# Recurrent attention stage: narrower input shares and state products, one input share moved, other fillers

### Which function is being tuned?

```python
def step(h, x_t):                                   # h: 8 x 128, x_t: layernorm(x)[:, t]
    hid = broadcast_to(h[:, None, :], enc.shape)    # enc: 8 x 64 x 128
    score = tanh(concatenate([hid, enc], axis=2) @ W_att) @ V_att
    attn = softmax(score)
    context = einsum('bs,bsh->bh', attn, enc)
    gz, gr, gh = split(concatenate([x_t, context], axis=1) @ Wi + b, 3)
    rz, rr, rh = split(h @ Uh, 3)
    z, r = sigmoid(gz + rz), sigmoid(gr + rr)
    return z * h + (1 - z) * tanh(gh + r * rh)

x = x + outputs_of_all_steps
```

### What was edited?

All `input_part` products and the state products of gates 1 and 0 write 64 columns (8 x 8) and not 128; the state product of the candidate and the kept part of the query stay at 128. The input share of gate 2 (the candidate) moves from in front of the scores to behind the turning of the softmax weights, in the place of two fillers of 320 columns. Fillers: one of 512 columns is new in front of the scores; the one behind the state products has 384 columns and not 256; the one of 256 columns behind the next step's input share of gate 1 goes. (In `keep_busy(3, n)`, 3 is the bank, n the columns.)

```diff
@@ -1149,8 +1149,8 @@
                 def gx(gate, s):
                     return GX[:, gate, :, ds(group * STEPS_A_PASS + s, 1)].rearrange("p b a -> p (b a)")
 
-                def repeated(cols):
-                    return cols.unsqueeze(1).to_broadcast([P, P // B, B])
+                def repeated(cols, n=P):
+                    return cols.unsqueeze(1).to_broadcast([P, n // B, B])
 
                 @block.tensor
                 def _(pe):
@@ -1168,7 +1168,7 @@
                         last.then_inc(sig[ready], 1)
 
                     def input_part(gate, bank, s):
-                        pe.matmul(psum[:, bank, 0:P], cst["ident"][:], repeated(gx(gate, s)), start=True, stop=False)
+                        pe.matmul(psum[:, bank, 0:B * B], cst["ident"][:], repeated(gx(gate, s), B * B), start=True, stop=False)
 
                     def turn_part(i, bank, ready):
                         pe.matmul(psum[:, bank, 0:B], crows[:, i, :], shares[:], start=False, stop=True)\
@@ -1195,24 +1195,24 @@
                         if s >= 1:
                             pe.wait_ge(sig["tanh_z_ready"], s)
                         input_part(0, 4, s)
-                        if s >= 1:
-                            pe.wait_ge(sig["candidate_input_ready"], s)
-                        input_part(2, 6, s)
+                        keep_busy(3, 512)
                         for i in range(2):
                             pe.wait_ge(sig["tanh_ready"], 2 * s + i + 1)
                             for p in range(PAIRS):
                                 last = pe.matmul(psum[32 * p:32 * p + 32, 1, 0:C], vneg[:, i, :], th[:, i, p, :],
                                                  start=i == 0, stop=i == 1)
                         last.then_inc(sig["scores_ready"], 1)
-                        pe.matmul(psum[:, 5, 0:P], uh[:, 1, :], repeated(hs), start=False, stop=False)
-                        pe.matmul(psum[:, 4, 0:P], uh[:, 0, :], repeated(hs), start=False, stop=False)
-                        keep_busy(3, 256)
+                        pe.matmul(psum[:, 5, 0:B * B], uh[:, 1, :], repeated(hs, B * B), start=False, stop=False)
+                        pe.matmul(psum[:, 4, 0:B * B], uh[:, 0, :], repeated(hs, B * B), start=False, stop=False)
+                        keep_busy(3, 384)
 
                         pe.wait_ge(sig["exp_ready"], s + 1)
                         for i in range(2):
                             last = pe.matmul(psum[C * i:C * i + C, 2, 0:B], attn[:], pick[:, i, :], start=True, stop=True)
                         last.then_inc(sig["attn_turned"], 1)
-                        keep_busy(3, 320, 2)
+                        if s >= 1:
+                            pe.wait_ge(sig["candidate_input_ready"], s)
+                        input_part(2, 6, s)
                         pe.wait_ge(sig["attnT_ready"], s + 1)
                         context_part(1, 3, "context_r_ready")
                         context_part(2, 1, "context_h_ready")
```

### What did one profiled run look like?

How to read it: one execution, slowest core, us unless ns; L and a number is a source line. 1 busy time by engine, 2 the same in 40 slices (tenths; PEclk the granted TensorE clock), 3 DMA queues, 4 the chain that set the end, 5 groups by cost and what they waited for, 6 DMA issues and landing times. The chain is left out here.

```text
span 5430.3 us, 111244 instructions
## 1 busy us (share of the span) xinstructions
PE 4614.9 (85%) x45321; PEld 3101.4 (57%) x45321; DVE 2883.8 (53%) x9510; ACT 2083.1 (38%) x4120; POOL 574.5 (11%) x1302
## 2 busy tenths in 40 slices
PE   4479999999999965889898888998778988788784
PEld 2356777777777753555555555555434665465463
DVE  6634555555555534776667777666455223433333
ACT  2233333333333322656656656666433332222221
POOL 3301111111111122111111111111000000000000
PEclk7689999999999986999999999999888998788886
DMA  0010000000000012000000000000010000000000
GB/s 25 2 32 9 2 2 2 2 2 2 2 2 2 2 57 58 2 7 6 4 9 4 4 9 4 7 1 1 1 40 1 1 38 6 1 1 1 1 1 9
DMA packets 32271, 49.21 MB, mean 9 GB/s; under 512 B 8244, under 2 KB 23638, under 8 KB 31136
## 3 DMA queue, kind: packets, MB, share of 16 engines
q1 hardware_dynamic: 28448, 38.27, 2.2%
q10 hardware_dynamic: 2304, 2.11, 0.1%
q0 software_dynamic: 1024, 1.78, 0.1%
HBM read 37.72 MB, written 4.19 MB: 8 GB/s over the span
## 5 line engine op out<-in xcount | busy, mean ns | idle before, releaser
L2286 DVE TENSOR_REDUCE l_m<-psum 128x2 bf16<-128x512 f32 x768 | 503.4, 692 | 151.9 <-PE psum L1891 149.7
L1160 PE MATMUL psum<-g_still,ident_bf 128*128 128x256 bf16 (+3 forms) x1808 | 488.1, 295 | 1.5 <-PEq L58 1.5
L2162 ACT ACTIVATE l_probs<-psum,l_mcol 128x1024 f32<-128x1024 f32 x384 | 406.3, 1109 | 159.9 <-PE psum L1929 159.9
L1171 PE MATMUL psum<-g_gx,ident 128*128 128x128 f32 x1536 | 415.9, 389 | 0.0
L1891 PE MATMUL psum<-l_kb,l_qmb 32*128 32x256 bf16 x1536 | 295.4, 273 | 55.9 <-DVE l_m L2286 52.2
L1239 ACT ACTIVATE g_th<-g_pre 128x256 f32<-128x256 f32 x512 | 191.4, 417 | 316.4 <-DVE g_pre L1272 316.4
L1171 PEld LDWEIGHTS psum<-g_gx,ident 128*128 128x128 f32 x1536 | 279.4, 195 | 12.6
L1929 PE MATMUL psum<-l_qm,l_keys 32*128 32x256 f32 x3072 | 265.8, 419 | 13.3 <-issue 13.3
L2173 ACT COPY l_heads_out<-psum 128x256 f32<-128x256 f32 (+1 forms) x292 | 130.0, 445 | 371.5 <-PE psum L1955 189.2
L1272 DVE TENSOR_TENSOR g_pre<-g_encp,psum 128x256 f32<-128x256 f32 x512 | 192.6, 417 | 133.2 <-PE psum L1189 122.6
L1955 PE MATMUL psum<-l_probs,l_v 128*32 128x256 f32 x3072 | 222.4, 410 | 46.6 <-DVE l_o L2326 29.1
(11 more groups left out here) (564 smaller groups left out, 9734.4 us busy)
## 6 DMA issues: line engine op xcount, KB each, us to landing
s_w<-in_S_w SPq DMA_DIRECT2D x16, 256.0 KB, 5.3
f_w<-in_F_w SPq DMA_DIRECT2D x2, 2048.0 KB, 12.5
l_wf<-in_L_W SPq DMA_DIRECT2D x6, 576.0 KB, 3.8
l_w<-in_L_W SPq DMA_DIRECT2D x1, 3072.0 KB, 10.3
l_nw<-in_L_nw SPq DMA_DIRECT2D x1, 2304.0 KB, 8.0
l_wc<-in_L_W SPq DMA_DIRECT2D x6, 384.0 KB, 3.0
h_w<-in_H_W ACTq DMA_DIRECT2D x16, 129.0 KB, 3.1
h_w<-in_H_W SPq DMA_DIRECT2D x16, 129.0 KB, 3.0
```

The lines of the kernel that those rows point to most:

```text
L1160: pe.matmul(psum[:, bank, 0:cols], cst["ident_bf"][:], still[:, 0:cols], start=True, stop=True)
L1171: pe.matmul(psum[:, bank, 0:P], cst["ident"][:], repeated(gx(gate, s)), start=True, stop=False)
L2162: act.activation(probs[:, u % 2, chunk, :].rearrange("p (g n) -> p g n", g=GROUP), psum[:, 0:GROUP, S * chunk:S * chunk + S], ACT.Exp, bia ...
L2286: dve.tensor_reduce(place, psum[:, c.bank(("max", u, g)), 0:x.tiles * x.width] .rearrange("p (t k) -> p t k", t=x.tiles), AX.X, ALU.min)\
```

### How long did it take before?

| what | before |
|---|---|
| median of three runs | 5433.77 us |
| the profiled execution, its own time | 5432.08 us |
| its span in the profile | 5430.3 us |
| stretch of the recurrent steps in the span | 452 to 1960 us |
| PE (TensorE matmul) busy in the whole span | 85% |
| DVE (VectorE) busy in the whole span | 53% |
| ACT (ScalarE) busy in the whole span | 38% |

### What did the forecast say?

The bound was 256 serial recurrent steps, a chain over TensorE, VectorE and ScalarE, with TensorE late before the scores. 0.18 us less some 0.02 us, 0.16 x 256 = 41 us, gave 5393 us, range 5376 to 5422.

### Faster or slower?

New time over old: 0.9968, so close to no change.

The kernel after took 5412.91 us (median of 16 runs, 5403.83 to 5426.40), the kernel before 5428.58 us (median of 16 runs): ratio 0.9968, 95% interval 0.9960 to 0.9977. By the ratio that is 17 us less (12.5 to 21.7 by the interval); the two medians lie 15.7 us apart. The forecast was 41 us less. The profiled execution after has a span of 5416.9 us.

A forecast was written before the change was run, and what follows sets the result against it.

The forecast's parts named there:

- The front: Before the scores: TensorE free at about 1605.13, so the first half of the scores hides under the second tanh; 0.18 us a step.
- the price of the second half: Scores behind the second tanh: only the second half, 0.22 us, follows it, ending near 1605.73 and not 1605.91.
- The delay: Between the end of the second tanh at 1605.46 and the second half of the scores: a semaphore delay of 0.05 us.
- The moved input share: Before the context products: two passes with fp32 weight loads, 0.3 to 0.4 us, replace the 0.44 us filler; even.
- queue edges: Allowance in the sum over a step: some 0.02 us taken off the 0.18 us gain.
- The step's end: Before the kept part's product: filler and share go, but the query hangs on the new part; 0 to 0.03 us.
- The strongest way to the other side: Less TensorE work lowers the granted clock; at 0.90 a step grows 0.33 us, time near 5477 us; chance of slower 0.07.

### Why was the prediction only partly right?

The forecast was 5393 us, 41 us less than before; measured were 17 us less (12.5 to 21.7). The direction and the place were right and the size was not. That 5412.91 us lies inside the stated range of 5376 to 5422 us is owed to the width of the range.

**The front came out as forecast, in part by luck.** The narrowed input share and the new filler in front of the scores were to keep TensorE for 0.61 us (0.26 and 0.35). They took 0.38 and 0.40 us, but overlap, so that the filler ends 0.61 us after the share starts (1602.62 to 1603.23), and the first half of the scores starts 0.05 us after the first half of the tanh has ended (1602.83 + 0.42 = 1603.25, weights load at 1603.30).

**The main cause of the measured gain** is that the first half of the scores now runs while ScalarE still computes the second half of the tanh. VectorE's wait for the scores fell from 0.956 to 0.890 us a step, 0.066 us. With 0.43 us more of filler in front of the scores, which makes both halves run together again, the step went from 5.859 to 5.924 us, and the gain was gone: before the change it was 5.900 us.

**The step that failed is the price of the second half.** The forecast took half of the 0.43 us that 16 passes (two for each fp32 product of the scores) had taken, 0.22 us, behind a delay of 0.05 us, and so had 0.18 us of gain a step. The delay was right; the 8 passes took 0.32 us, which alone takes 0.10 us off the gain. The time of a group has two parts: from the start of its first pass to the start of its last four, 0.19 us for 16 passes and 0.08 us for 8, and the 0.24 us of those last four, which stays whole. The forecast halved both. Of the 0.12 us a step by which the measured 0.042 us falls short of the forecast 0.16 us, this explains 0.10 us; the rest, 0.02 us, is of the size of the rounding of the rows that it was read from. With that second half cut from 8 passes to the 2 of one product, it still took 0.30 us, 0.08 us to the start of the second pass and 0.22 us for that pass. The Trainium skill, "TensorE: Matmul & The Clock Gate", section "Single matmul latency", gives a lone bf16 product of the full array at full clock a constant of about 166 ns plus its columns, an estimate of 192 ns for 64 columns. The trace agrees in kind: a single pass of these fp32 products has a median of 219 ns in the kernel before and of 231 ns after.

**The moved input share was called even** with the filler whose place it took. It was not quite: 0.47 us against 0.44 us, and the wait for the first context product grew from 0.251 to 0.272 us. With the share put back in front of the scores, still with 64 columns, the step was 5.835 and not 5.859 us. So 0.023 us of the 0.066 us went there, 6 us in the stage. This is the second, smaller miss. In the sum it does not show, since the 0.02 us that the forecast allowed for queue edges, none of them named, happened to be as large.

**The step's end was right:** taking a filler and half of a share away there moved nothing, 0.65 us from the new part to the next query sum in both traces.

**The strongest way to the other side**, a lower clock from less work, did not happen with this change, since the clock stayed at 1.00. But it was near, and priced far too low: without the filler of 512 columns in front of the scores the clock fell to 0.50 for the rest of the stage and the kernel took 6063.6 us, where the forecast had thought of 0.90 and 5477 us. The new filler is no part of the gain by its time (at full clock the same 60 steps took 5.857 us each with 256 columns and with 512), but without it the clock fell.

**What stays open:** the stage accounts for 10.6 us (1504.6 - 1494.0) of the measured 17 us. The rest, 2 to 11 us by the interval, is not seen in the recurrent stretch of the one trace of each kernel, and outside that stretch no instruction was changed. In the single profiled executions of the kernel before, of this one and of five variants of it, the span without that stretch was between 3917 and 3943 us, in no order that follows the changes, so one trace of each cannot say what it is. The kernel with the share put back has the shorter step in its trace, but a median of 5419.45 us against 5412.91 us. The intervals of their ratios to before overlap (0.9968 to 0.9998 and 0.9960 to 0.9977), so which of the two is faster as a whole is not shown.

### What carries over to other kernels?

When work is split so that one half hides under its producer, do not price the half that stays behind at half the time. Only the stretch between its first and its last start shrinks; the last pass still has to run through. Here 8 passes of 16 took 0.32 of 0.43 us, and since they now also had to wait out the delay behind their producer, the step's wait fell by 0.066 us and not by half of 0.43 us. Before you put work in the place of a filler, ask whether that filler ended before the wait did: there 0.03 us of length came back as 0.02 us on every step. A filler that no chain goes through may still carry the clock: cut it in a run by itself and look at the granted clock over the whole stage before you call it free.

### What did the runs show of the hardware?

- The clock fell with less work in each step, and once stayed down. With no filler in front of the scores it fell from 1.00 to 0.50 at about 478 us, after stretches in which TensorE was busy 5.54 of 6 us, and stayed at 0.50 to 2586 us, although TensorE was busy 97% of the last 686 us (666.62 of 686). With 256 columns there it fell once, between 800 and 900 us, and came back to 1.00 by itself. With 512 it held. The Trainium skill, "TensorE: Matmul & The Clock Gate", section "What's actually happening", names the two levels 1.2 and 2.4 GHz; the traces agree, 0.50 and 1.00 and only means between them where a window has both.
- Halving the columns of an input share did not halve its time in front of the scores: four passes of 128 columns took 1.03 us, two of 64 columns 0.38 us and four of 64 columns 0.60 us (the kernel with the share put back), so two more passes of 64 columns cost 0.22 us, 0.11 us each.
- The four fp32 products of a half, 32 output partitions each, start their passes in fours. The last four of 16 passes start 0.19 us after the first pass, the last four of 8 start 0.08 us after it, and with one product alone (2 passes) the second also starts 0.08 us after the first. So leaving out three of the four products shortened the group only from 0.32 to 0.30 us.
